# A graph layer with eight experts: second product turned round, all low parts split on VectorE

## The diff under test

- The second layer is turned round: `hid` is now stationary (blocks of 128 columns: slots 0 to 127 high; slots 128 to 191 high beside their low parts; slots 0 to 127 low) and the weights move, 512 columns at a time. Each of the 16 steps has five matmuls into two banks.
- The output comes out with rows on partitions. `turn_out`, `add_y`, `cross_y` and `take_y` go; VectorE sums the banks and a broadcast b2 in three operations in piece 2 of the next expert, ScalarE scales by the row's weight.
- The first layer rotates through four banks instead of three.
- GpSimd subtracts no weights. VectorE splits three blocks in each of the first four pieces' turns and five in each of the last four (12 and 20 per expert). The low part of `hid` is written in two operations.
- In the mixing loop `turn_xn2` and the gate come after the second half of the aggregation and around `attend`; the logits on VectorE come after the additions to X.

```diff
-    ROWS = 2 * SB                       # SB = 96
+    SB, HALF = P, P // 2
+    ROWS = SB + HALF
+    FEW, MANY = CH - 1, CH + 1
...
-        hid = em("hid", [P, HT, 2 * SLOTS], F32R)
+        hid = em("hid", [P, HT, 2 * ROWS], F32R)
...
@@ gpsimd
-            def split_end(k): ...
             for e in range(NE):
-                for c in range(NCH):
-                    split_end(e * NP + c + LEAD)
                 if e < NE - 1:
                     pool.wait_ge(xgT_out, e * 2 + 2)
                     gather(e + 1)
...
@@ tensor, mixing
                 aggregate(t, 0)
-                turn_xn2(t - 1)
                 spread(t + 1)
                 aggregate(t, 1)
+                turn_xn2(t - 1)
+                attend(t)
                 pe.wait_ge(xn2T_ready, t)
                 gate(t - 1)
-                attend(t)
...
@@ tensor, experts
+            def slot_product(q, slot, row):
+                w_hi, w_lo = parts[:, slot, 0, row, :], parts[:, slot, 1, row, :]
+                first_hi, rest, first_lo = hid[:, q, 0:SB], hid[:, q, SB:2 * SB], hid[:, q, 2 * SB:]
+                begins, ends = q == 0, q == HT - 1
+                mm(PY[0][:], first_hi, w_hi, start=begins, stop=False)
+                mm(PY[0][:], first_hi, w_lo, start=False, stop=False)
+                mm(PY[0][:], first_lo, w_hi, start=False, stop=ends)
+                mm(PY[1][:], rest, w_hi, start=begins, stop=False)
+                return mm(PY[1][:], rest, w_lo, start=False, stop=ends)
...
-                            for d in range(KD):
-                                if q == 0 and d == KD - 1:
-                                    pe.wait_ge(pre_ready, e * HT + (HT + 2))
-                                last = split_product(PO[d], c % WR, j, d, hid[:, q, :], q == 0, q == HT - 1)
+                            if q == 0 and not first:
+                                pe.wait_ge(y_summed, e * 2)
+                            last = slot_product(q, c % WR, j)
...
-                    if c == 0 and not first:
-                        turn_out(e - 1)
...
@@ scalar
+            def weigh_y(e):
+                for c, n in enumerate((SB, HALF)):
+                    act.wait_ge(y_summed, e * 2 + (c + 1))
+                    av(y[0:n, c, :], y[0:n, c, :], ACT.Copy, scale=slot_w[0:n, ds(e, 1), c]).then_inc(y_ready, 1)
...
@@ vector, mixing
-                if not first:
-                    logits(t - 1)
                 dve.wait_ge(agg_parts, t * 2 + 1)
...
                 v.tensor_tensor(xt, xt, PM[0:TP, :], ALU.add).then_inc(x2_step, 1)
+                if not first:
+                    logits(t - 1)
...
@@ vector, experts
             def hid_lo(e, q):
-                v.tensor_tensor(hid[:, q:q + 2, SLOTS:], gel[:, q % 4:q % 4 + 2, :], hid[:, q:q + 2, 0:SLOTS].bitcast(F32),
+                two = slice(q % 4, q % 4 + 2)
+                v.tensor_tensor(hid[:, q:q + 2, 2 * SB:], gel[:, two, 0:SB], hid[:, q:q + 2, 0:SB].bitcast(F32), ALU.subtract)
+                v.tensor_tensor(hid[:, q:q + 2, ROWS:ROWS + SLOTS - SB], gel[:, two, SB:], hid[:, q:q + 2, SB:SLOTS].bitcast(F32),
                                 ALU.subtract).then_inc(hid_lo_ready, 1)
+            def sum_y(e, n):
+                if n == 0:
+                    v.tensor_tensor(y[:, 0, :], PY[0][:], b2_all[:], ALU.add).then_inc(y_summed, 1)
+                elif n == 1:
+                    v.tensor_tensor(y_low[:], PY[1][HALF:P, :], b2_all[HALF:P, :], ALU.add).then_inc(y_low_ready, 1)
+                else:
+                    v.tensor_tensor(y[0:HALF, 1, :], PY[1][0:HALF, :], y_low[:], ALU.add).then_inc(y_summed, 1)
...
                         if c < NCH and j > 0:
-                            split_lo(e, c + LEAD, j - 1, CH - 2)
-                        if c >= NCH and (not last_one or c + LEAD < NP):
-                            split_lo(e + (c + LEAD) // NP, (c + LEAD) % NP, j, CH)
+                            split_rows(e, (c * FEW + j - 1,), last_one)
+                        if c >= NCH:
+                            at = NCH * FEW + (c - NCH) * MANY + j
+                            split_rows(e, (at, at + 1) if j == CH - 1 else (at,), last_one)
```

More of the change, by code:

```diff
@@ L84, in gps_layer @@
     SLOTS = 188
-    SB = 96
+    SB, HALF = P, P // 2
     BLOCKS = (slice(0, SB), slice(SB, SLOTS))
-    ROWS = 2 * SB
+    ROWS = SB + HALF
     FILLED = (SB, CAP - SB)
@@ L97, in gps_layer @@
     EARLY, LATE = LEAD + 1, 2
-    assert SLOTS >= CAP and CH == KD and WR == NCH
+    FEW, MANY = CH - 1, CH + 1
+    assert ROWS >= SLOTS >= CAP and CH == KD and WR == NCH
     xn2_rows = nc.dram_tensor("xn2_rows", (N, D), F32, kind="Internal").ap()
@@ L118, in gps_layer @@
         b1T = keep("b1T", [P, NE * HT])
-        b2T = keep("b2T", [P, NE * KD])
         gwT = keep("gwT", [P, KD, NE])
@@ L207, in gps_layer @@
         b1_row = first("b1_row", [NE * HT, P])
-        b2_row = first("b2_row", [NE * KD, P])
         second = Region(nc, late)
@@ L258, in gps_layer @@
         xgT = em("xgT", [P, KD, 2 * SLOTS], F32R)
-        yT = em("yT", [P, KD, SLOTS])
-        y_cross = em("y_cross", [P, KD, SLOTS])
         y = em("y", [SB, 2, D])
+        y_low = em("y_low", [HALF, D])
+        b2_all = em("b2_all", [P, D])
         pre = em("pre", [P, 4, SLOTS])
@@ L272, in gps_layer @@
         slot1h = em("slot1h", [TP, 2, T, ROWS], BF16)
-        slot_map = em("slot_map", [VALS, 2, ROWS])
+        slot_map = em("slot_map", [VALS, 2, 2 * SB])
         rows_zeroed = sem("rows_zeroed"); edges_in = sem("edges_in"); x_in = sem("x_in")
@@ L305, in gps_layer @@
         raw_in = [sem(f"raw_in{i}") for i in range(WR)]
-        w_hi_ready = sem("w_hi_ready"); w_lo_ready = sem("w_lo_ready"); w_end_ready = sem("w_end_ready"); piece_out = sem("piece_out")
+        w_hi_ready = sem("w_hi_ready"); w_lo_ready = sem("w_lo_ready"); piece_out = sem("piece_out")
         first_gathered = sem("first_gathered")
@@ L309, in gps_layer @@
         hid_out = sem("hid_out"); pre_ready = sem("pre_ready"); hid_hi_ready = sem("hid_hi_ready")
-        hid_lo_ready = sem("hid_lo_ready"); gelu_done = sem("gelu_done"); y_cross_ready = sem("y_cross_ready"); yT_ready = sem("yT_ready")
-        y_out = sem("y_out"); y_ready = sem("y_ready"); y_stored = sem("y_stored")
+        hid_lo_ready = sem("hid_lo_ready"); gelu_done = sem("gelu_done"); b2_in = sem("b2_in"); y_low_ready = sem("y_low_ready"); y_summed = sem("y_summed")
+        y_ready = sem("y_ready"); y_stored = sem("y_stored")
         EDGE_STEPS, EXP_AT, GEN_STEPS = 8, 2, 9
@@ L365, in expert @@
                         sp.wait_ge(w_lo_ready, e * NP + (c + LEAD + 1))
-                        sp.wait_ge(w_end_ready, e * NP + (c + LEAD + 1))
                         load_piece(e + ahead // NP, ahead % NP)
@@ L374, in _ @@
                 sp.wait_ge(w_lo_ready, c + 1)
-                sp.wait_ge(w_end_ready, c + 1)
                 load_piece(0, WR + c)
@@ L439, in _ @@
             g.memset(xg[:], 0.0)
+            g.memset(slot_map[:], 0.0)
+            for at in (SLOTS, ROWS + HALF - (ROWS - SLOTS)):
+                g.memset(hid[:, :, at:at + ROWS - SLOTS].bitcast(F32), 0.0)
             g.iota(vals[:, :, :, 0], [[0, T], [0, NE]], base=0, channel_multiplier=1, allow_small_or_imprecise_dtypes=True)
@@ L459, in add_rows @@
             def add_rows(e):
-                pool.wait_ge(y_ready, 2 * e + 4)
+                pool.wait_ge(y_ready, 2 * e + 2)
                 for c, n in enumerate(FILLED):
@@ L463, in add_rows @@
                                          in_=y[0:n, c, :], in_offset=None, compute_op=ALU.add).then_inc(y_stored, 16)
[L465 to L471, removed]
             pool.wait_ge(xn2_stored, 16 * T)
@@ L534, in _ @@
                 last.then_inc(pe_setup, 1)
-            pe.wait_ge(small_in, 80)
+            pe.wait_ge(small_in, 64)
             ps = begin(S_SMALL)
             tr(ps[:, 0:NE * HT], b1_row[:], ident[:])
-            tr(ps[:, 128:128 + NE * KD], b2_row[:], ident[0:NE * KD, 0:NE * KD])
             for k in range(KD):
@@ L759, in _ @@
                 slot_join(e, bank[6])
-            PH, PX, PO = (bank[0], bank[1], bank[4]), (bank[2], bank[3]), (*bank[5:8], bank[4])
+            PH, PX, PY = (bank[0], bank[1], bank[4], bank[7]), (bank[2], bank[3]), (bank[5], bank[6])
             WIDE = max(SLOTS, 256)
@@ L774, in turn_in @@
                     last.then_inc(xgT_out, 1)
-            def turn_out(e):
-                pe.wait_ge(yT_ready, e + 1)
-                for c in range(2):
-                    for d in range(KD):
-                        last = tr(PX[c][0:BLOCKS[c].stop - BLOCKS[c].start, d * P:(d + 1) * P], yT[:, d, BLOCKS[c]], ident[:])
-                    last.then_inc(y_out, 1)
             def split_product(ps, slot, row, col, moving, start, stop):
@@ L793, in expert @@
                     pe.wait_ge(w_lo_ready, e * NP + (c + 1))
-                    pe.wait_ge(w_end_ready, e * NP + (c + 1))
                     if c == 0:
```

(79 more changed lines are left out.)

## What the kernel has to compute

```python
xn = layernorm(x)
x  = x + leaky(segment_sum((xn @ W)[src] * edge_weight, dst)) + linear_attention(xn)
xf = layernorm(x)
probs = softmax(xf @ gate_w.T + gate_b)            # 8 experts, top 2 per row
sel_w, sel_idx = top_k(weights.T, 187)             # 187 rows per expert
h   = gelu(xf[sel_idx] @ w1 + b1)                  # 512 -> 2048
out = h @ w2 + b2                                  # 2048 -> 512
x[sel_idx] += out * sel_w
```

## Where the time went without the edit

| | |
|---|---|
| median of 3 runs | 712.21 us (712.07 to 716.51) |
| the profiled execution | 712.01 us, span 710.3 us |
| busy in the span | PE 628.6, PEld 561.5, DVE 549.4, ACT 337.6, POOL 161.2 us |
| busy between 520 and 560 us | PE 39.77, PEld 39.52, DVE 34.89, ACT 30.57, POOL 18.13 of 40 us, granted clock 1.00 |
| busy between 370 and 390 us (first expert) | PE 17.66, DVE 13.75, ACT 13.21, POOL 5.71 of 20 us, granted clock 0.77 |
| DVE low part of a weight block | 128x512, 192 times, mean 681 ns |
| POOL low part of a weight block | 128x512, 64 times, means 1290 and 1607 ns |
| DVE low part of `hid` | 128x376, 64 times, mean 1119 ns |

### One profiled run, no edit

The page is one execution under the profiler, slowest core; times in us unless marked ns, Lnnn a source line. Parts: engine busy times, 40 slices in busy tenths (PEclk is TensorE's granted clock), DMA queues, the critical chain, the costliest instruction groups (busy, mean ns, idle before and its releaser), DMA issues.

```text
span 710.3 us, 14044 instructions
## 1 busy us (share of the span) xinstructions
PE 628.6 (88%) x4512; PEld 561.5 (79%) x4512; DVE 549.4 (77%) x1245; ACT 337.6 (48%) x718; POOL 161.2 (23%) x182
## 2 busy tenths in 40 slices
PE   2998999998999999962478999999999999999993
PEld 2877777777777777751258899999999999999992
DVE  4499999999745656549977959888897979798851
ACT  2531111121243343323016658686886958586841
POOL 4500000000000000010013404436361625345341
PEclk9699999999999999985558999999999999999997
DMA  8900000000001111134043573967767695949511
GB/s 237 253 1 1 0 0 0 0 0 0 3 0 59 34 53 43 44 111 183 0 146 115 191 244 121 285 205 245 239 212 247 197 316 176 303 154 279 179 23 22
DMA packets 43935, 87.38 MB, mean 123 GB/s; under 512 B 2510, under 2 KB 2673, under 8 KB 43908
## 3 DMA queue, kind: packets, MB, share of 16 engines
q1 hardware_dynamic: 40367, 80.80, 34.1%
q0 software_dynamic: 3072, 6.13, 4.3%
q10 hardware_dynamic: 468, 0.10, 0.1%
HBM read 78.85 MB, written 8.18 MB: 123 GB/s over the span
## 4 chain that ended last, share of the span: by engine, by line
PE 63%; DVE 21%; issue 8%; ACT 2%; DVEq 2%; DMA 1%; POOL 1%; SPq 0%; ACTq 0%; POOLq 0%
PE bank L787 18%; PE bank L788 12%; PE bank L578 8%; PE bank L660 5%; PE bank L550 5%; DVE pre L1520 3%; PE bank L602 3%; PE bank L593 3%; DVE parts L1482 2%; DVE hid L1495 2%; PE bank L526 2%; DMA raw_qk<-in_L_mix_W_qkv_dram 1%; DVE slot1h L1466 1%; DVE X L1291 1%; PE bank L781 1%
## 5 line engine op out<-in xcount | busy, mean ns | idle before, releaser
L997 ACT ACTIVATE parts<-raw 128x512 fp32r<-128x512 f32 x256 | 142.4, 618 | 33.4 <-PE bank L788 30.2
L787 PE MATMUL bank<-xgT,parts 128*128 128x376 f32 x512 | 151.7, 339 | 3.2 <-DVE pre L1520 1.8
L787 PE MATMUL bank<-hid,parts 128*128 128x376 f32 x512 | 152.0, 338 | 1.4 <-DVE pre L1520 1.4
L788 PE MATMUL bank<-xgT,parts 128*128 128x256 f32 x512 | 144.0, 281 | 0.0
L788 PE MATMUL bank<-hid,parts 128*128 128x256 f32 x512 | 143.9, 281 | 0.0
L1482 DVE TENSOR_TENSOR parts<-raw,parts 128x512 fp32r<-128x512 f32 x192 | 122.8, 681 | 24.3 <-ACT parts L997 23.0
L787 PEld LDWEIGHTS bank<-xgT,parts 128*128 128x128 f32 x512 | 97.3, 190 | 4.1 <-DVE pre L1520 2.3
L787 PEld LDWEIGHTS bank<-hid,parts 128*128 128x128 f32 x512 | 96.2, 188 | 3.7 <-DVE pre L1520 3.2
L788 PEld LDWEIGHTS bank<-xgT,parts 128*128 128x128 f32 x512 | 98.9, 193 | 0.0
L788 PEld LDWEIGHTS bank<-hid,parts 128*128 128x128 f32 x512 | 96.7, 189 | 0.0
L468 POOL TENSOR_TENSOR parts<-raw,parts 128x512 fp32r<-128x512 f32 x32 | 41.3, 1290 | 179.2 <-ACT parts L997 179.2
(11 more groups left out here) (245 smaller groups left out, 918.5 us busy)
## 6 DMA issues: line engine op xcount, KB each, us to landing
raw<-in_L_ffn_w_dram SPq DMA_DIRECT2D x64, 1024.0 KB, 6.2
out_dram<-X SPq DMA_DIRECT2D x10, 250.0 KB
xn_rows<-xn_t SPq DMA_DIRECT2D x10, 250.0 KB
X<-in_x_dram SPq DMA_DIRECT2D x1, 2240.0 KB
raw_qk<-in_L_mix_W_qkv_dram SPq DMA_DIRECT2D x1, 2048.0 KB, 9.0
raw_g<-in_L_gnn_W_dram SPq DMA_DIRECT2D x1, 1024.0 KB, 18.3
Wv<-in_L_mix_W_qkv_dram SPq DMA_DIRECT2D x1, 1024.0 KB, 21.4
Wo<-in_L_mix_W_out_dram SPq DMA_DIRECT2D x1, 1024.0 KB, 21.8
```

Source lines behind the costliest of these rows:

```text
L787: mm(ps[:, 0:2 * SLOTS], parts[:, slot, 0, row, cols], moving, start=start, stop=False, skip_group_check=True)
L788: return mm(ps[:, 0:WIDE], parts[:, slot, 1, row, cols], moving[:, 0:WIDE], start=False, stop=stop, skip_group_check=True)
L997: av(parts[:, c % WR, 0, j, :], raw[:, c % WR, j, :], ACT.Copy).then_inc(w_hi_ready, 1)
```

## Measured

Change in run time: +7.8%.

The changed kernel takes 770.14 us (median of four runs, 768.66 to 770.77); the kernel before took 713.75 us beside it. The ratio is 1.078, interval 1.074 to 1.083. Forecast were 701.5 us, 696 to 708.

The account below looks back on a forecast made before the run. The prediction took TensorE to set the time in the expert stage and VectorE to hold the first expert. Its terms (-4.5 experts, -1.2 tail, -2 first expert, -3.6 mixing) sum to -11.3 us: 701.5 us, range 696 to 708.

Parts of the forecast that it names:

- The strongest way to slower: First layers: `hid` subtraction stays at 1.15 us though GpSimd rests; VectorE needs 24.5 us against 18.6; experts end about 724 us.
- The sum of 11.3 us: Whole kernel: the forecast's gains over expert stage, first expert, mixing and tail add up to -11.3 us.
- Second layer, 18.8 us for 80 matmuls of 512 columns: Each expert's second layer: 80 matmuls at 0.23 us take 18.8 us against 18.6 for 64 pairs before.
- The output turn's 0.9 us: Expert stage: turning the output back, 0.9 us, goes; 0.65 us less for each of seven experts, -4.5.
- VectorE alone can carry the splits: First layer: VectorE needs 4.7 us per piece against TensorE's 4.64, plus 1.8 once; the fourth bank absorbs that.
- Mixing, -3.6 us: Mixing stage: the turn's 0.38 us wait goes, residual additions start 0.45 us earlier; about 0.4 us for each of nine tiles.
- First expert, -2 us: First expert, held by VectorE: gains some 2 us, as its one-hot maps take 1.1 instead of 2.2 us.
- Tail, -1.2 us: From last matmul to scatter: the chain becomes three sums and a scaling, about 2.8 us, so -1.2.

## Review

### Why the prediction was wrong

**The main cause.** The change moved the cut of each expert's 187 rows from 96 to 128, so the second gather and the second scatter have 59 rows instead of 91. With those 59-row DMAs replaced by ones of 64 rows (gather) and of 48 and 11 rows (scatter) and all else kept, the kernel fell from 770.1 to 715.6 us. With a 59-row DMA and nothing else put into the kernel before, that rose from 713 to 775.6 us. With 58 rows instead of 59, the changed kernel took 732.5 us. The cut is thus shown to be the cause, and the count of rows, not their bytes, to be what matters.

The packets of GpSimd's queue tell how the rows were dealt out: 13440 with 59 rows, 7680 with 58 and 2944 with 64, 48 and 11, for 6.1 to 6.2 MB each time. The Trainium skill, DMA: Bandwidth & Descriptors, section "Why a DMA increments its semaphore by 16 and not by 1", states that a DMA is spread over the largest number of engines up to 16 that divides its slowest dimension. By that rule 59 rows go through one engine, 58 through two, 91 through 13, and 64 or 48 through 16. The traces agree. At the end of the kernel no other transfer is under way. There the 128 rows of the first scatter keep most of the 16 engines busy, and 44 of the 59 rows of the second need 6.9 us at the share of about one engine (windows 753 to 755 and 760.1 to 767 us; packets, MB, share of 16 engines):

```profile
q0 software_dynamic: 128, 0.23, 83.8%
```

```profile
q0 software_dynamic: 44, 0.09, 7.1%
```

Beside the rows go packets of 8 bytes: 885 (15 times 59) in that scatter, 406 (14 times 29) in one of 58 rows, 21 (3 times 7) in one of 91 rows. They number what 15, 14 and 3 engines without rows would have to send to make as many packets as each engine with rows. The traces don't number the engines, so which one carried the 59 rows stays open.

**How it reaches the time.** The 59-row scatter landed 19.9 us after its issue. Weight loads issued 5 to 12 us after it landed after 14 to 16 us instead of 5.5 to 9. One of these loads feeds the last split of the expert, and the split of the next expert's input stands behind that on ScalarE and VectorE. TensorE stood still for 4.7 to 6.3 us, 31.3 us in six experts, and ran at half clock behind it (6.3 us and then 5.3 us, to 572.9, in the expert shown). The second to the seventh expert took 44.0 to 48.1 us, 278.1 together, against 39.0 each without the 59-row DMAs.

That the loads wait on the engine that has the rows can be seen when the rows are through, at 563.5 us. Three loads of 1 MB, issued at 551.6, 553.8 and 556.4 us, haven't landed then; yet most engines have nothing left to do, and from 565 to 566.5 us the loads' packets fill the share of one (windows 564 to 566 and 565 to 566.5 us):

```profile
564.00:566.00 2.00, 0.00 (x0) 0.00 (x0) 2.00 (x4) 2.00 (x5) 1.22 (x1) 1.00 0.13 52
```

```profile
q1 hardware_dynamic: 22, 0.04, 6.8%
```

Of the 58.8 us between the two profiled executions (769.1 and 710.3), 43.2 lie in these six experts. The first product of the first expert started 6.5 us later (380.84 instead of 374.39), and that expert took 0.8 us less. The last expert and the end of the kernel took 9.9 us more, 61.7 instead of 51.8, as the last scatter landed 15.4 us after its issue instead of 4.5.

**The step that failed.** The sum had terms for matmuls, vector operations and waits, and none for the DMAs. It took over the gather and the scatter as they were, at no cost and without a reason, though the diff changes their row counts by setting the block to 128. The runs showed 54.6 us in that place (770.1 with the 59-row DMAs, 715.6 without). The strongest way to slower was sought in VectorE's load, a `hid` subtraction that stays at 1.15 us, and that didn't come: it fell as forecast. (The sum of 11.3 us taken from 712.2 gives 700.9 and not 701.5. And by its own terms, four pieces of 4.7 us, 1.8 for the sums and eight subtractions 0.6 us longer, VectorE's work in the first layer would in that case have been 25.4 us and not 24.5. Nothing hangs on either.)

**Where the forecast gain of 11 us went.** With the 59-row DMAs gone the kernel took 715.6 us, not 701.5. In the profiled executions it was 2.6 us slower than the kernel before: the first product of the first expert started 4.5 us later (378.86 instead of 374.39), and the eight experts with the end gave back 1.9.

- *Second layer, 18.8 us for 80 matmuls of 512 columns: right.* They start 0.23 us apart, 18.7 us in all. The output turn's 0.9 us is gone too: the first layer with it took 19.34 us (501.94 to 521.28), and takes 18.45 without it (506.23 to 524.68).
- *Missed: the input's turn.* Its eight transposes took 0.62 us before (535.71 to 536.33) and take 1.78 us now, 1.16 us more in each expert. The forecast had put the turn at 0.9 us. The transposes alternate between 128 and 60 rows instead of 96 and 92, and so do their widths. The rows of the kernel before, then of the changed kernel without 59-row DMAs:

```profile
535.71 0.83 PE L773 MATMUL bank<-ident,xg 96*128 96x96 f32 x8
536.33 0.42 PE L787 MATMUL bank<-hid,parts 128*128 128x376 f32 x1
```

```profile
538.68 1.85 PE L763 MATMUL bank<-ident,xg 128*128 128x128 f32 x8
...
540.46 0.50 PE L778 MATMUL bank<-parts,hid 128*128 128x512 f32 x1
```

  The Trainium skill, TensorEngine Tiling (Array Packing), section "Key Properties", says that changing the tiling mode drains the engine; that 128 rows beside 60 change it is not shown by a run here. An expert so takes 39.0 us instead of 39.13, and not 38.5.
- *VectorE alone can carry the splits: right.* Forecast were 4.7 us of work per piece of the first layer against TensorE's 4.64, hidden by the fourth bank; TensorE was busy 40.00 of 40 us. Giving the blocks back to GpSimd cost 21.8 us. The reason given, that VectorE's `hid` subtraction is slowed by GpSimd's, held as well: beside GpSimd's subtractions the two parts of the `hid` subtraction take 781 and 686 ns, alone 417 and 278. The Trainium skill, SBUF — State Buffer, section "Who interferes with whom", says that a VectorE instruction with two SBUF inputs contends with a GpSimd instruction that reads SBUF; these means agree.
- *Mixing, -3.6 us: the mechanism right, the size too large, the gain lost elsewhere.* Tiles are 10.96 us apart instead of 11.33, and from ScalarE's first copy of A to its last it is 103.4 us instead of 105.6, 2.2 less. But all of it starts later: the first write to A came at 46.5 us instead of 42.8 (45.7 without the 59-row DMAs). Putting back a load of b2 that nothing reads restored 42.4 us and, each time measured against the kernel before, took the ratio from 1.003 to 0.997.
- *First expert, -2 us: mis-sized.* From its first reduction to the next expert's it took 48.7 us before and 48.2 without the 59-row DMAs. The one-hot maps did fall from 2.2 to 1.15 us, but only three of the eight had stood at 2.2. From its first product to the next expert's there was no gain at all: 49.24 us before, 49.38 without the 59-row DMAs. The stage also starts later: the first one-hot map at 358.9 instead of 357.5 us, the first gather at 365.0 instead of 362.9, the first product at 378.86 instead of 374.39.
- *Tail, -1.2 us: about half.* From the last matmul's start to the scatter's: 747.0 to 750.6 us, 3.6 us against 4.2 (696.7 to 700.9). Behind it the 59-row scatter cost more than this gave: 10.9 us of landing, as said above.

### What to carry to other kernels

When a diff changes a tile's row count, go through the DMAs that carry the same slice: their time can hang on the divisors of the count and not on the bytes, and one awkward count (59 rows of 2 KB here) delays the large loads behind it. Compare packets per queue of the two profiles at equal bytes; it is a quick sign, and the packets under 512 bytes say how many were added. And where the last load of a phase has little slack, price what a late landing costs with the clock's drop behind it: here 5 to 9 us for each of six experts, with waits of 4.7 to 6.3 us.

### What the runs showed of the hardware that was not expected

- Gather and scatter of one expert with 59 rows made 1680 packets in place of 384 (13440 and 3072 over eight experts), for the same rows; 1320 of the 1680 have 8 bytes.
- The 59 rows of a scatter went one after the other, 0.18 us each, where 128 rows kept 84% of 16 engines busy.
- A DMA of 59 rows of 2 KB took 19.9 us to land, while 1 MB loads issued 5.3 us ahead of it and 1.1 us behind it took 5.0 and 5.8 us.
- Eight float32 transposes alternating between 128 and 60 rows took 1.78 us, alternating between 96 and 92 rows 0.62 us, both at full clock.
- Taking a 16 KB load away from the start made a 2 MB load issued 3 us later land after 10.7 instead of 9.0 us, and the first write to A come 3 us later. Its cause stays open.
